# A recursive DLRM tower on 8 cores: biases by VectorE and by gathers in the place of bias matmuls

## What was changed

n2's bias is loaded by a broadcast to all partitions, VectorE adds it as it moves n2's result out of PSUM, and ScalarE's tanh then works in place in SBUF. The biases of the second layers of AND and OR are two more rows of the table; three more gathers (two of AND's, one of OR's) at the end of the chain add them to `rem`. The places of some small work move: the dense rows and `late` are loaded later, and VectorE's sum over the NOT fields comes four units later.

```diff
-BIAS_ROW = {"n2": 0, "z": 2}
-BIASES = 4
-BIAS_AT = 1
-LATE_AT = AT["n2", 1] + 6
+LATE_AT = AT["o1", 0] + 2
+DENSE_IN_AT = LATE_AT + 2
+Z_BIASES = ANDS + ORS
+N_BIAS = F + F + SLOTS + SLOTS * F + SLOTS
+NUMBERS = N_BIAS + Z_BIASES
...
-NOTS_LEFT_AT = AT["a1", 1] + 1
+NOTS_LEFT_AT = AT["a1", 1] + 5
-DENSE_AT = AT["n1", 1] + 1
+DENSE_AT = AT["a1", 0] + 6
...
                 if u == 3:
-                    sp.dma_start(bias_raw, bias_rows).then_inc(bias_in, 16)
-            sp.dma_start(dense_raw, dense).then_inc(dense_in, 16)
+                    sp.dma_start(n2_bias[:, :], n2_bias_in.to_broadcast([P, H])).then_inc(bias_in, 16)
...
+                if u == DENSE_IN_AT:
+                    sp.dma_start(dense_raw, dense).then_inc(dense_in, 16)
...
                 gather(rem[:, :], tables, L_REST + f, rem_in, ALU.add)
+
+            for b in range(Z_BIASES):
+
+                pool.wait_ge(rem_in, 16 * (F + b))
+                gather_rows(rem[:, :], tables, num_sb[:, N_BIAS + b:N_BIAS + b + 1], rem_in, ALU.add)
...
-                if name in BIAS_ROW:
-                    for r in range(SUMS[i]):
-                        add_bias(bank(i, r)[:, :], BIAS_ROW[name] + c)
-                    begun = [True] * SUMS[i]
...
-                act.wait_ge(unit_done, u + 1)
-                act.activation(nots[:, r, c * COLS:(c + 1) * COLS], bank(i, r)[:, :], ACT.Tanh).then_inc(act_read, 1)
+                wait_read(act, i, r)
+                half = nots[:, r, c * COLS:(c + 1) * COLS]
+                act.activation(half, half, ACT.Tanh).then_inc(nots_turned, 1)
...
                 dve.wait_ge(unit_done, u + 1)
+                if name == "n2":
+
+                    dve.wait_ge(bias_in, 16)
+                    dve.tensor_tensor(nots[:, r, half], bank(i, r)[:, :], n2_bias[:, half], ALU.add).then_inc(dve_read, 1)
+                    return
...
-                        wait_read(dve, STAGE_NO["n2", c], NOTS - 1)
+                        dve.wait_ge(nots_turned, NOTS * (c + 1))
...
-                dve.wait_ge(rem_in, 16 * F)
+                dve.wait_ge(rem_in, 16 * (Z_BIASES + F))
...
-        "tables": np.concatenate([a[f"tbl_{f}"] for f in range(F)]), "units": units, "bias_rows": bias_rows,
-        "late_bias": late_bias, "ident_in": ident_in,
+        "tables": np.concatenate([a[f"tbl_{f}"] for f in range(F)] + [a["L0_rec_ba2"].reshape(1, H), a["L0_rec_bo2"].reshape(1, H)]), "units": units,
+        "n2_bias_in": a["L0_rec_bn2"].reshape(1, H), "late_bias": late_bias, "ident_in": ident_in,
```

More of the change, by code:

```diff
@@ L89 @@
 D_ONES, D_W, D_BIAS, DCOLS = P, 2 * P, 2 * P + T1, 2 * P + T1 + T2
-NUMBERS = F + F + SLOTS + SLOTS * F + SLOTS
+Z_BIASES = ANDS + ORS
+N_BIAS = F + F + SLOTS + SLOTS * F + SLOTS
+NUMBERS = N_BIAS + Z_BIASES
 Fill = namedtuple("Fill", "unit part kind slot k0 stage result blocks", defaults=(0, 0, FB))
@@ L161, in read_by_act @@
 def read_by_act(stage):
-    return STAGES[stage][0] in TURNED + ("n2", "t1")
+    return STAGES[stage][0] in TURNED + ("t1",)
 def read_count(stage, result):
@@ L177, in turned_for, with tower @@
     return None
-def tower(nc, tables, units, bias_rows, late_bias, dense, numbers, ident_in, y_dram):
+def tower(nc, tables, units, n2_bias_in, late_bias, dense, numbers, ident_in, y_dram):
     f32, f32r, i32 = mybir.dt.float32, mybir.dt.float32r, mybir.dt.int32
@@ L197, in tower @@
         pair = sb("pair", [P, ANDS, COLS])
-        bias_sp = sb("bias_sp", [BSTACK, COLS + PICK], f32r)
+        n2_bias = sb("n2_bias", [P, H])
         late = sb("late", [P, LATE_COLS])
@@ L218, in tower @@
         y_rows = sb("y_rows", [P, Y_TILE])
-        bias_raw = staged[0:BSTACK, :, :].rearrange("p a b -> p (a b)")[:, 0:COLS + BIASES]
         zeros = X[:, X_WARM, :, :, :].rearrange("p a b c -> p (a b c)")
@@ L240, in tower @@
         rem_in, rem_steps = sem("rem_in"), sem("rem_steps")
-        pick_ready, bias_hi, bias_split = sem("pick_ready"), sem("bias_hi"), sem("bias_split")
+        nots_turned = sem("nots_turned")
         dense_hi, dense_split = sem("dense_hi"), sem("dense_split")
@@ L307, in gather, with gather_rows @@
             def gather(dst, table, lst, where, op=ALU.bypass):
+                gather_rows(dst, table, lists[:, lst:lst + 1], where, op)
+            def gather_rows(dst, table, which, where, op):
                 pool.indirect_dma_start(
                     out=dst, out_offset=None, in_=table,
-                    in_offset=bass.IndirectOffsetOnAxis(ap=lists[:, lst:lst + 1], axis=0),
+                    in_offset=bass.IndirectOffsetOnAxis(ap=which, axis=0),
                     bounds_check=table.shape[0] - 1, oob_is_err=False, compute_op=op).then_inc(where, 16)
@@ L354, in fill @@
                 t.then_inc(fill_done, 1)
-            def add_bias(ps, row):
-                pe.wait_ge(bias_split, 1)
-                pe.matmul(ps, bias_sp[:, COLS + row * P:COLS + (row + 1) * P], bias_sp[:, 0:COLS], start=True, stop=False)
             def warm_up(ps, times):
@@ L513, in read_turned @@
                     act.wait_ge(turned_lo, KC // 2 + c)
+                    act.wait_ge(dense_split, 1)
                     kept = pair[:, r, :]
                 else:
-                    act.wait_ge(bias_split, 1)
                     kept = staged[:, 2 * c + r, :]
@@ L559, in _ @@
                     split_w(later)
-                if u == BIAS_AT:
-                    act.wait_ge(bias_in, 16)
-                    act.activation(bias_sp[:, 0:COLS], bias_raw[:, 0:COLS], ACT.Copy).then_inc(bias_hi, 1)
                 for i, r in WHOLE.get(u, ()):
@@ L601, in _ @@
             f_no = num_sb[:, 2 * F + SLOTS:2 * F + SLOTS + SLOTS * F].rearrange("p (s f) -> p s f", f=F)
-            slot_no = num_sb[:, 2 * F + SLOTS + SLOTS * F:]
+            slot_no = num_sb[:, 2 * F + SLOTS + SLOTS * F:N_BIAS]
             def slot_rows():
@@ L618, in slot_rows @@
                 dve.tensor_copy(lists[:, L_NOT:L_PAIR], slot_row[:, 0:NOTS]).then_inc(lists_ready, 1)
[L620 to L629, removed]
             def pair_rows():
@@ L782, in _ @@
                 for i, r in WHOLE.get(u, ()):
-                    if STAGES[i][0] in ("o1", "z"):
+                    if STAGES[i][0] in ("n2", "o1", "z"):
                         read_result(u, i, r)
@@ L797, in _ @@
                     count_terms()
-                if u == BIAS_AT:
-                    split_bias()
                 if u == SOURCES_AT:
@@ L831 @@
            a["W_top2"].reshape(1, T1 // P, P, T2).transpose(0, 2, 1, 3).reshape(1, P, UCOL)])
-    vectors = np.concatenate([a["L0_rec_b" + s].reshape(2, COLS) for s in ("n2", "a2", "o2")])
     late_bias = np.concatenate([a["L0_rec_bo1"], a["W_top3"].reshape(-1)]).reshape(1, LATE_COLS)
-    pick = np.zeros((BIAS_IN, BIASES), np.float32)
-    z = BIAS_ROW["z"]
-    for r in range(z):
-        pick[r, r] = 1
-    for c in range(2):
-        pick[z + c, z + c], pick[z + 2 + c, z + c] = ANDS, ORS
-    bias_rows = np.zeros((BSTACK, COLS + BIASES), np.float32)
-    for p0 in (0, BLO):
-        bias_rows[p0:p0 + BIAS_IN] = np.concatenate([vectors, pick], axis=1)
     numbers = np.concatenate(
         [np.cumsum([0] + VOCAB[:-1])] + [a["L0_rec_" + s].reshape(-1) for s in ("not_idx", "and_pairs", "or_pairs")]
-        + [np.tile(np.arange(F), SLOTS), np.arange(SLOTS)])
+        + [np.tile(np.arange(F), SLOTS), np.arange(SLOTS)]
+        + [sum(VOCAB) + np.repeat(np.arange(2), (ANDS, ORS))])
     numbers = np.tile(numbers.astype(np.int32), (P, 1))
@@ L874 @@
     args = [nc.dram_tensor(name, feeds[0][name].shape, mybir.dt.from_np(feeds[0][name].dtype), kind="ExternalInput").ap()
-            for name in ("tables", "units", "bias_rows", "late_bias", "dense", "numbers", "ident_in")]
+            for name in ("tables", "units", "n2_bias_in", "late_bias", "dense", "numbers", "ident_in")]
     y = nc.dram_tensor("y", (P, 1), mybir.dt.float32, kind="ExternalOutput").ap()
```

## The program it belongs to

```python
x_not = take(e, [2, 3], axis=1)
t = tanh(relu(x_not @ Wn1 + bn1) @ Wn2 + bn2)
iv = e.at[:, [2, 3], :].set(t)
def pair_fuse(pairs, W1, b1, W2, b2):
    v = concatenate([take(iv, pairs[:, 0], axis=1), take(iv, pairs[:, 1], axis=1)], axis=-1)
    return relu(v @ W1 + b1) @ W2 + b2
and_out = pair_fuse([[0, 1], [2, 3]], Wa1, ba1, Wa2, ba2)
or_out = pair_fuse([[4, 5]], Wo1, bo1, Wo2, bo2)
remaining = fields in no pair
z = (and_out.sum(axis=1) + or_out.sum(axis=1) + sum of iv over remaining) / (2 + 1 + number remaining)
h = relu(concatenate([z, dense_ctx], axis=1) @ W_top1 + b_top1)
h = relu(h @ W_top2 + b_top2)
y = h @ W_top3
```

## Where the time went without the edit

| what | value |
|---|---|
| time, median of 3 (lowest, highest) | 190.66 us (173.07, 192.28) |
| profiled execution | 171.62 us, span 169.8 us |
| granted TensorE clock, all cores | 0.998 to 1.0 |
| TensorE busy | 162.5 us (96%), 1043 matmuls |
| VectorE, ScalarE busy | 118.1 us, 99.3 us |
| chain of waits | PE 90%, DMA 5% |
| TensorE busy, 107 to 130 us and 130 to 153 us | 23.00 us and 23.00 us |
| DMA engines' busy share, 61 to 84, 107 to 130, 130 to 153 us | 0.54, 0.99, 0.71 |
| bias matmuls L359 | 6 of 395 to 398 ns, first at 37.8, last at 145.8 us |
| VectorE's read of a z result (L708, 128x512) | 683 to 693 ns |
| tanh of an n2 result (L541), two | 1.09 us from 49.40 |
| waits of ScalarE for weights, 108.6 to 115 us | 4 times, 3.3 us in all |
| bytes moved by DMA | 41.81 MB, of which 4.20 MB by the gathers' queue |

### Its profile

The page is one execution under the profiler, slowest core; times in us unless marked ns, Lnnn a source line. Parts: engine busy times, 40 slices in busy tenths (PEclk is TensorE's granted clock), DMA queues, the critical chain, the costliest instruction groups (busy, mean ns, idle before and its releaser), DMA issues.

```text
span 169.8 us, 2702 instructions; the slowest of 8 cores (168.5 to 169.8 us)
## 1 busy us (share of the span) xinstructions
PE 162.5 (96%) x1043; PEld 147.5 (87%) x1043; DVE 118.1 (70%) x155; ACT 99.3 (58%) x123; POOL 27.8 (16%) x21
## 2 busy tenths in 40 slices
PE   6967999999999999999999999999999999999983
PEld 5747999998888889999998888899999988888982
DVE  3661796884488857846664999687965289999721
ACT  3341977539565564556549878566342498778430
POOL 2500384000401404640530050000000000000000
PEclk9999999999999999999999999999999999999999
DMA  5889999999999985644639999999997547996000
GB/s 116 254 228 320 312 321 342 322 313 332 326 247 335 328 283 151 201 168 129 225 127 183 331 262 277 319 329 359 338 376 271 183 172 241 302 297 231 0 0 0
DMA packets 12867, 41.81 MB, mean 246 GB/s; under 512 B 2591, under 2 KB 2719, under 8 KB 12854
## 3 DMA queue, kind: packets, MB, share of 16 engines
q1 hardware_dynamic: 10550, 37.44, 66.5%
q0 software_dynamic: 2304, 4.20, 10.5%
HBM read 45.82 MB, written 0.00 MB: 270 GB/s over the span
## 4 chain that ended last, share of the span: by engine, by line
PE 90%; DMA 5%; issue 1%; DVE 1%; POOL 1%; ACT 0%; POOLq 0%; DVEq 0%
PE acc_ps L471 14%; PE acc_ps L473 14%; PE acc_ps L472 14%; PE acc_ps L391 13%; PE acc_ps L390 13%; PE acc_ps L389 13%; PE fill_ps L353 5%; DMA rows<-tables,lists 4%; DMA num_sb<-numbers 1%; PE acc_ps L359 1%; POOL rows L308 1%; PE acc_ps L465 1%; PE acc_ps L386 0%; PE acc_ps L387 0%; PE acc_ps L407 0%
## 5 line engine op out<-in xcount | busy, mean ns | idle before, releaser
L675 DVE TENSOR_TENSOR wsp<-wraw,wsp 128x1024 fp32r<-128x1024 f32 x69 | 83.0, 1223 | 28.1 <-ACT wsp L489 24.8
L489 ACT ACTIVATE wsp<-wraw 128x1024 fp32r<-128x1024 f32 x69 | 72.3, 1061 | 37.2 <-PE acc_ps L391 16.7
L389 PE MATMUL acc_ps<-X,wsp 128*128 128x256 f32 x188 | 54.0, 287 | 0.0
L391 PE MATMUL acc_ps<-X,wsp 128*128 128x256 f32 x188 | 53.2, 283 | 0.0
L390 PE MATMUL acc_ps<-X,wsp 128*128 128x256 f32 x188 | 53.2, 283 | 0.0
L471 PE MATMUL acc_ps<-wsp,X 128*128 128x512 f32 (+1 forms) x114 | 43.4, 380 | 0.0
L473 PE MATMUL acc_ps<-wsp,X 128*128 128x512 f32 (+1 forms) x114 | 42.6, 373 | 0.0
L472 PE MATMUL acc_ps<-wsp,X 128*128 128x512 f32 (+1 forms) x114 | 42.5, 373 | 0.0
L389 PEld LDWEIGHTS acc_ps<-X,wsp 128*128 128x128 f32 x188 | 36.0, 192 | 0.1
L390 PEld LDWEIGHTS acc_ps<-X,wsp 128*128 128x128 f32 x188 | 36.0, 192 | 0.1
L391 PEld LDWEIGHTS acc_ps<-X,wsp 128*128 128x128 f32 x188 | 36.0, 191 | 0.0
(11 more groups left out here) (76 smaller groups left out, 62.9 us busy)
## 6 DMA issues: line engine op xcount, KB each, us to landing
wraw<-units SPq DMA_DIRECT2D x69, 512.0 KB, 8.4
late<-late_bias SPq DMA_DIRECT2D x1, 640.0 KB, 16.9
pair<-dense SPq DMA_DIRECT2D x1, 324.0 KB
staged<-bias_rows SPq DMA_DIRECT2D x1, 141.1 KB
rows<-tables,lists POOLq DMA_INDIRECT x8, 11.1
rem<-tables,lists POOLq DMA_INDIRECT x8, 7.4
ident<-ident_in SPq DMA_DIRECT2D x1, 72.0 KB, 4.7
num_sb<-numbers SPq DMA_DIRECT2D x1, 48.0 KB, 2.3
```

Of the source, the lines that this page charges most:

```text
L389: pe.matmul(out, w[:, 0, :], x[:, :, 0, :], start=first, stop=False)
L391: mm = pe.matmul(out, w[:, 1, :], x[:, :, 0, :], start=False, stop=last)
L489: act.activation(wsp[:, u % SPLIT, 0, :], wraw[:, u % RAW, :], ACT.Copy).then_inc(w_hi, 1)
L675: dve.tensor_tensor(wsp[:, u % SPLIT, 1, :], wraw[:, u % RAW, :], wsp[:, u % SPLIT, 0, :].bitcast(f32), ALU.subtract).then_inc(w_split, 1)
```

## Measured

Slower: a run takes 4.9% more time than it did.

| | before | after |
|---|---|---|
| median (lowest, highest) | 181.87 us (171.46, 192.28), 4 runs | 180.92 us (179.59, 184.56), 4 runs |
| profiled execution | 171.62 us | 181.03 us |
| span of the slowest core | 169.8 us | 179.2 us |
| spans of the cores | 168.5 to 169.8 us | 172.3 to 179.2 us |
| granted TensorE clock | 0.998 to 1.0 | 0.979 to 0.999 |

The change made the kernel slower: the ratio of its runs to those of before is 1.0494, interval 1.0438 to 1.055.

The account below looks back on a forecast made before the run. TensorE was taken to bound the kernel where the change acts. 171.6 us plus 7.2 us lost in z less 0.2 us for z's last bias matmul gave 178.6, lowered to 177.5 us for quicker gathers; range 170.5 to 183.

Parts of the forecast that it names:

- The chain of gathers: Gathers into `rem`: eighth lands at 109.7 us, three more at 10 to 12 us each, last at 142, next split 145.8.
- the way to "no change": Gathers of one same row land in 7.4 us, the last by 132; VectorE hardly waits: 171.5 us; within 2% 0.42.
- TensorE's wait in z: In z, units split ahead carry TensorE to 138.6 us; next split ready at 145.8: 7.2 us lost.
- The early wait for n2's copies: After n2's first half, VectorE's add precedes tanh; copies some 2 us later would hold TensorE about 1.5 us.
- The late wait swallows the early one: The stall in z hangs on the gathers, so it swallows early gain and small wait; only 0.24 us stays.
- the clock at nothing: After the waits: no term for a lower TensorE clock in 171.6 + 7.2 - 0.2 = 178.6 us.
- the deduction for quicker gathers: Some gathers into `rem` may be quicker, so 177.5 us was said in place of 178.6.
- The bias matmuls: Six bias matmuls go from TensorE; a pair holds 0.47 us of the chain, so six are worth 1.4 us.

## Afterwards

### Why the prediction was wrong where it was, and right where it was

The main cause: the three gathers of z's biases stand at the end of a chain of eleven that run one after another, and the last lands after VectorE has come to the sum that waits for it. VectorE does its work in program order, so all its splits of weights (the low part of each weight unit, which TensorE needs) stand behind that sum too, 7.74 us on the slowest core, and TensorE runs dry. With the gathers left out the ratio to the kernel before fell from 1.049 to 1.014; with the gathers kept and only the sum moved eight units later it fell to 1.020. The second cause is smaller: VectorE's add ahead of n2's tanh, and the load of n2's bias ahead of the weights, make TensorE wait 2.4 to 5.1 us near 54 us, and they are what keeps the kernel without the gathers above 1. The two overlap: with n2's tanh straight from PSUM and the gathers kept, the ratio was 1.064, and with both parts left out 1.003.

- **The chain of gathers: right.** The forecast had the eleventh landing at 142 us and the next split ready at 145.8; on the slowest core it landed at 143.1 and the split was ready at 146.9. The three gathers took 12.5, 11.8 and 11.6 us from issue to landing. That each would be about as slow as the slowest of the eight (12.3 us), and not as the median of 7.4 us (the way to "no change"), was the right choice: six of the eight are for fields that stand in a pair and fetch no row, so the median tells little of a gather that does. There was some luck in the size: 12.3 us was the longest landing on the slowest core alone, and on the other seven cores before the change the longest was 9.4 to 11.4 us. The Trainium skill, page "DMA: Bandwidth & Descriptors", section "Anatomy of one DMA — SWDGE (gpsimd) path", has a fit of 2.0 us plus the bytes at 436 GB/s; for 512 KB that is an estimate of 3.2 us. The measured 11.6 to 12.5 us beside weight loads at a DMA share near 1 decide here.
- **TensorE's wait in z: mis-sized in its parts.** The forecast had TensorE run dry at 138.6 us and wait 7.2 us. On the slowest core it ran dry at 142.8 us and waited 4.1, since the early wait had already made it late; on the others it waited 0 to 3.9 us. With n2's tanh straight from PSUM, so that little of the early wait was left (1.7 us on the slowest core), that core ran dry at 139.5 us and waited 10.5. The forecast had said that the end of the hole hangs on the gathers and not on when TensorE gets there. That held but for the 1.1 us by which they landed later.
- **The early wait for n2's copies: mis-sized.** This is TensorE's wait for VectorE's copies of n2's rows, behind the add and the tanh. The forecast said 1.5 us, about the gain of the bias matmuls; it was 2.4 to 5.1 us on the eight cores, and the kernel without the bias gathers was still 1.4% slower than before. With the load of n2's bias left out (and no bias gathers) it was 2.4 us on seven cores and 2.8 on the eighth: behind VectorE's three splits two adds (1.28 us together), two tanhs (1.23 us), a split on ScalarE and one on VectorE stand in a row before the copies. With the tanh straight from PSUM as well, it was gone on seven cores. The rest came with the load: the change puts 512 KB in the place of 141 KB ahead of the fifth weight unit. The forecast had no term for it, and in the kernel without gathers and with tanh from PSUM it cost 1.3% (ratio 1.003 with the load, 0.990 without).
- **"The late wait swallows the early one": right in direction, short in size.** This holds for the cores whose late wait is long. With n2's tanh straight from PSUM and the gathers kept, the ratio didn't fall but rose, from 1.049 to 1.064: VectorE's sum behind the gathers began 3.5 us later on average and TensorE stood for up to 10.5 us.
- **The step that failed: the clock at nothing, and the deduction for quicker gathers.** The forecast's sum, 171.6 + 7.2 - 0.2 = 178.6 us, took every matmul after a wait at its full pitch, and so put the clock at nothing without a reason. After both waits of the slowest core TensorE went for a while at the lower of its two levels, 1.2 in the place of 2.4 GHz: granted clock 0.84 from 50 to 61 us and 0.90 from 140 to 150 us, pitch 0.43 in the place of 0.23 us, about 1.5 and 1.4 us. The Trainium skill, page "TensorE: Matmul & The Clock Gate", section "Wait — 56ns, not 53.3ns?", gives 426.7 ns from start to start for 512 columns at 1.2 GHz. The trace agrees (0.43 us). With 1.4 us of clock behind the late wait and 1.1 us of later landing the sum would have been 181.1; the profiled run took 181.03 us and the median is 180.92. Taking 1.1 us off that sum for "quicker gathers", to 177.5 us, went the wrong way: the three took 11.6 to 12.5 us, at and above the upper end of the 10 to 12 that the forecast had. So of the 3.5 us between 177.5 and 181.03 about 1.4 are the clock and 2.2 the gathers' size.
- **The bias matmuls: likely right as a price, spent elsewhere.** 1.4 us were forecast; with tanh from PSUM, no bias gathers and no load of n2's bias the kernel took 0.990 of the time before, 1.8 us less. That run loads no bias for n2 or z at all, so the matmuls' share of the 1.8 us is not shown by itself.

So the forecast had the direction, from the profiled run of before, and the wait that makes the kernel slower. It forecast 1.034 times that run where 1.049 was measured. Against the median of before that was known then, 190.66 us, the same 177.5 us would have read as 7% faster, and against the later one, 181.87 us, as 2% faster, which the kernel is not.

### What to carry to other kernels

Work that waits for a late event belongs as late in an in-order engine's program as its reader allows: here eight units later took the ratio from 1.049 to 1.020 with no other change. Price a chain of dependent gathers by those that fetch rows while the DMA is full, not by the median, and ask of a load whether it stands ahead of the stream that feeds the bottleneck. Where TensorE would otherwise be busy throughout, add the clock to the price of a wait of some microseconds: here about 1.4 us behind each of 4.1 us.

### What was not expected of the hardware

- Behind TensorE's wait of 4.09 us in z the slow matmuls were not the first: those at 147.26 to 147.95 still had the full pitch of 0.23 us, those from 148.24 to 151.2 one of 0.43. Behind the wait of 10.5 us, in the kernel with n2's tanh straight from PSUM, they were slow from 150.59 on, and the granted clock was 0.60 already in the window of the wait (140 to 150 us).
- Not every wait cost clock. In the changed kernel it didn't fall behind the waits of 0.8 to 1.5 us in z, and did behind one of 2.1 us there. With the gathers and the load of n2's bias left out, TensorE waited 2.4 us for the copies on seven cores, and from 50 to 60 us the granted clock was 0.83 on three of them and 1.00 on four.
- A gather of one and the same row to all 128 partitions (4 KB each, 512 KB) was no quicker than one of 128 rows: 11.6 to 12.5 us, against 12.3 us of the slowest before and 7.3 and 9.5 us of the two just ahead of them in the same trace. The DMA engines' busy share was 1.0 beside the first two kinds and 0.86 and 0.89 beside the last two, so the fuller DMA may be the whole difference; no run separates it from the kind of rows.
- An earlier TensorE made a later kernel: taking away most of a wait of 2.4 to 5.1 us near 54 us moved VectorE's sum from 140.7 to 144.2 us on average over the cores, and the third gather of the chain already stood 5.3 us later (65.8 against 60.5 us).
